# Selective scan over 16 channel states: the second channel half takes the state pairs in reverse order and reads rows of B and C that still lie in their buffers

## The chip, the cores and the metric

The kernel runs on the 8 cores of one Trainium2 chip. The metric is the device time of the slowest core, in microseconds. All cores run the same program on different data, with no traffic between them.

## The reference

The layer permutes 4096 tokens of 256 channels (two images), runs two Mamba blocks over them (one forwards, one over the flipped sequence), permutes both results back and joins them with a 1x1 convolution. What matters here is the block's selective scan, with 512 inner channels and 16 states per channel:

```
dA = exp(delta_t * A)                    # (channel, state)
h  = h * dA + (delta_t * x_t) * B_t      # B_t: one value per state
y_t = sum over states of h * C_t         # C_t: one value per state
```

`B_t` and `C_t` hang on the token and the state, not on the channel; the 512 channels all use the same rows. The order in which states and channels are worked off is free, except that each (channel, state) has its own recurrence in time.

## The kernel before

Four cores share an image. Each of them runs the whole scan of both directions for it and then makes a quarter of the output rows. A direction is cut into 8 chunks of 512 tokens; a chunk of a direction is a **unit**, and there are 16 units. Channels lie on the 128 partitions, in 4 blocks. A unit is worked off in 16 **steps**: 8 for the first channel half (blocks 0 and 1), 8 for the second (blocks 2 and 3), each step for one pair of states. So step s of a unit takes half `s // 8` and pair `s % 8`, and g = 16 n + s counts the 256 steps of the program.

A step has four tiles of 128x512 (two states by two blocks), and each engine has its part in it:

- POOL multiplies `u = delta * x` by the two B rows, one instruction of 128x2048 into a ring buffer `hb` of 5 steps (L1277). In 10 of the 16 steps of a unit (11 in two of the units) it later multiplies two of the four scanned tiles by a C row (L1207), three steps behind. It also makes `u` (L1216) and issues indirect gathers (L1225, L1234, L1248, L1253).
- ACT makes the four `dA` tiles in PSUM (L1139), saves the last column of each scan as the state (L1011, L1018), and does the work that makes the next unit.
- DVE scans the four tiles (L1342) and multiplies two of them, or all four in the remaining steps, by the C rows (L1348).
- PE transposes and sums the tiles over the states (L821), and makes the next unit's products.
- SP issues nearly all DMAs, in one program order.

**The rows.** The B and C rows of a unit are written to DRAM (`bc_scr`) by ACT, and SP reads them back broadcast over 128 partitions, two rows in one load of 512 KB: `load_b(g)` into one of `B_RING` = 2 buffers, `load_c(g)` into one of `C_RING` = 4 buffers. That is 256 + 256 loads. A buffer is `g % 2` or `g % 4`, and each has its semaphore, on which POOL and DVE wait for a count of `g // ring + 1` loads. Before it loads, SP waits until the step that last used the buffer is through: `load_b(g)` for POOL's L1277 of step g - 2, `load_c(g)` for the C multiplications of step g - 4. All waits of SP stand in the order of its program, which for each g is `load_b(g)`, `load_c(g - 1)`, then **pieces** (512 KB tiles of the permutation matrices, into a ring of 8, L610, up to four for one g), stores of normalised rows (L618), a store of `y` (L623) at s = 7 and 15, and a load of the next input (L630) at s = 12. So a wait in `load_b(g)` holds back everything behind it.

The prologue, before the first step, searches the permutation for the first tiles and makes unit 0.

Of the kernel before, what the change touches and what calls it, by code (L numbers as in the profile page):

```python
# [12 lines left out]
P = 128  # L13
# [4 lines left out]
DIN, DS, DTR, TAPS = 512, 16, 16, 4  # L18
T = 512
NCH = L // T  # L20
# [5 lines left out]
UNITS = DIRS * NCH  # L26
# [6 lines left out]
RING = 5  # L33
HALVES = 2
KH = KI // HALVES
PAIRS = DS // 2
STEPS_PER_UNIT = HALVES * PAIRS
BLOCKS = 4
B_RING, C_RING = 2, 4
# [31 lines left out]
def vector_alone(n):  # L71

    return (4, 7, 9, 12, 15) if n in (GATHER_UNITS, NCH - 1) else (1, 4, 7, 9, 12, 15)


def vector_blocks(g):
    n, s = divmod(g, STEPS_PER_UNIT)
    return BLOCKS if s in vector_alone(n) else BLOCKS - 2


def find_steps():
# [416 lines left out]
def scan_phase(nc, t, lay, y_ps, da_ps, g_ps, xt_scr, xn_scr, y_scr, bc_scr, rows, perm, perm_set, out_st, again_out, all_sems, again):  # L498
# [4 lines left out]
    def sem(of):  # L503
        return all_sems(name + of)
# [6 lines left out]
    ident, hb, x_in, x_pre, xs = lay.ident, lay.hb, lay.x_in, lay.x_pre, lay.xs  # L511
    u, y_tok, proj, state = lay.u, lay.y_tok, lay.proj, lay.state
    b_bc, c_bc, a_neg = lay.b_bc, lay.c_bc, lay.a_neg
# [26 lines left out]
    bc_out, b_ld, c_ld = sem("bc_out"), [sem(f"b_ld{i}") for i in range(B_RING)], [sem(f"c_ld{i}") for i in range(C_RING)]  # L540
# [9 lines left out]
    def took(kind, n):  # L550
        return index[kind, n] + 1

    def vector_times_c(g, b):
        return sum(vector_blocks(o) for o in range(g)) + min(b + 1, vector_blocks(g))

    def pool_times_c(g):

        return sum(vector_blocks(o) < BLOCKS for o in range(g + 1))

    def saves(g):  # L560

        return 2 * (g + 1)
# [6 lines left out]

    def state_of(g, b):  # L570
        n, s = divmod(g, STEPS_PER_UNIT)
        half, pair = divmod(s, PAIRS)
        return state[n // NCH], 2 * pair + b // 2, KH * half + b % 2

    def rows_done(i):

# [38 lines left out]
    def sync_program(sp):  # L615
# [45 lines left out]
        else:  # L661
            weights.load_x(sp, t, 0)
            weights.load_projections(sp, t, 0)
            for b in range(2):
                sp.dma_start(x_in[b], xt_scr[b].rearrange("p (k n) -> p k n", k=KD)).then_inc(x_ld[b], 16)
        def load_b(g):
            n, s = divmod(g, STEPS_PER_UNIT)
            first = 2 * (s % PAIRS)
            if s == 0:
                sp.wait_ge(bc_out, 16 * (n + 1))  # L670
            if g >= B_RING:
                sp.wait_ge(bu_ready, g - B_RING + 1)
            sp.dma_start(b_bc[g % B_RING], bc_scr[n, first:first + 2].rearrange("(o s) t -> o (s t)", o=1).to_broadcast([P, 2 * T])
                         ).then_inc(b_ld[g % B_RING], 16)

        def load_c(g):
            n, s = divmod(g, STEPS_PER_UNIT)
            first = DS + 2 * (s % PAIRS)
            if g >= C_RING:
                if pool_times_c(g - C_RING):  # L680
                    sp.wait_ge(hc_pool, pool_times_c(g - C_RING))
                sp.wait_ge(hc_vector, vector_times_c(g - C_RING, BLOCKS))
            sp.dma_start(c_bc[g % C_RING], bc_scr[n, first:first + 2].rearrange("(o s) t -> o (s t)", o=1)
                         .to_broadcast([P, 2 * T])).then_inc(c_ld[g % C_RING], 16)


        for g in range(UNITS * STEPS_PER_UNIT):
# [11 lines left out]
            n, s = divmod(g, STEPS_PER_UNIT)  # L699
# [499 lines left out]
    def gpsimd_program(pool):  # L1199
        def times_c(g):  # L1200
            first = vector_blocks(g)
            if first == BLOCKS:
                return
            h = hb[g % RING][:, first:]
            pool.wait_ge(saved, saves(g))
            pool.wait_ge(c_ld[g % C_RING], 16 * (g // C_RING + 1))
            nc.gpsimd.tensor_tensor(h, h, c_bc[g % C_RING][:, T:].unsqueeze(1).to_broadcast([P, BLOCKS - first, T]),  # L1207
                                    ALU.mult).then_inc(hc_pool, 1)

        def times_step(n, half):  # L1210
# [54 lines left out]
        for n in range(UNITS):  # L1265
            for s in range(STEPS_PER_UNIT):
                g = n * STEPS_PER_UNIT + s
                half = s // PAIRS
                if g >= C_LAG:
                    times_c(g - C_LAG)  # L1270
                pool.wait_ge(u_ready, HALVES * n + half + 1)
                pool.wait_ge(b_ld[g % B_RING], 16 * (g // B_RING + 1))
                if g >= RING:
                    pool.wait_ge(summed, g - RING + 1)
                both = u[:, KH * half:KH * (half + 1)].unsqueeze(1).to_broadcast([P, 2, KH, T])
                rows_b = b_bc[g % B_RING].rearrange("p (s t) -> p s t", s=2).unsqueeze(2).to_broadcast([P, 2, KH, T])
                nc.gpsimd.tensor_tensor(hb[g % RING].rearrange("p (s k) t -> p s k t", s=2), both, rows_b,  # L1277
                                        ALU.mult).then_inc(bu_ready, 1)
                if s == 2:
                    times_step(n, 1)  # L1280
                if n + 1 < UNITS and s == 12:
                    times_step(n + 1, 0)
                if not again:
                    if g in Z_ROWS_AT:
                        gather_z(Z_ROWS_AT[g])
                    if g in Y_ROWS_AT:
                        gather_y(Y_ROWS_AT[g])
                    if g in GATE_AT:
                        gate(GATE_AT[g])
                    for i in range(EARLY_TILES, NEYE):  # L1290
                        if FIND_AT[i] + GATHER_LATER == g:
                            if i < NT:
                                gather_x(i)
                            gather_value(i)
                    if GATHER_UNITS * STEPS_PER_UNIT <= g < GATHER_UNITS * STEPS_PER_UNIT + EARLY_TILES:
                        gather_value(g - GATHER_UNITS * STEPS_PER_UNIT)
                    if n == FLAG_UNIT and s == 2:
                        pool.wait_ge(value_got, 16 * NEYE)
                        nc.gpsimd.tensor_scalar(lay.hit, lay.vals, 1.0, None, ALU.is_equal).then_inc(hit_ready, 1)
                    if n == FLAG_UNIT and s == 10:  # L1300
                        pool.wait_ge(taken, took("flag", 0))
                        pool.wait_ge(fault_done, 1)
                        nc.gpsimd.tensor_scalar(perm[:, 0:2], lay.fault[0:1], 0.0, None, ALU.is_equal).then_inc(perm_set, 1)
# [13 lines left out]
    def vector_program(dve):  # L1317
# [25 lines left out]
                                         ALU.mult, ALU.add).then_inc(scanned, 1)  # L1343

        def times_c(g, b):
            dve.wait_ge(c_ld[g % C_RING], 16 * (g // C_RING + 1))
            dve.wait_ge(scanned, BLOCKS * g + b + 1)
            nc.vector.tensor_tensor(hb[g % RING][:, b], da_ps[:, b], c_bc[g % C_RING][:, b // 2 * T:(b // 2 + 1) * T],  # L1348
                                    ALU.mult).then_inc(hc_vector, 1)

        nc.vector.memset(x_pre[:, :, 0:PAD], 0.0).then_inc(pad_clear, 1)
# [18 lines left out]
        for n in range(UNITS):  # L1370
            front = n + 1 < UNITS
            for s in range(STEPS_PER_UNIT):
                g = n * STEPS_PER_UNIT + s
# [217 lines left out]
```

## Time and profile before

| | us |
|---|---|
| median of 3 runs | 1897.49 (1895.35 to 1903.63) |
| the profiled execution, its own time | 1895.91 |
| its span, slowest core (core 2) | 1894.1 |
| spans of the 8 cores | 1880.6 to 1894.1 |

The profiled execution's time is 1.8 us above its longest span, and 1.6 us under the median of the runs. In the profile POOL is the GpSimd engine, DVE the vector engine, ACT the scalar engine, PE the tensor engine, PEld its weight loads, SP the engine that issues DMAs; a q behind the name is the engine's sequencer.

### The profile page before, as it was taken

To read this page: it belongs to the slowest core of one execution; us is meant where nothing else is said; L and a number is where in the kernel's file an instruction comes from. 1 tells how busy PE (TensorE), PEld (TensorE's weight loads), DVE (VectorE), ACT (ScalarE), POOL (GpSimd) and SP (SyncE) were. 2 spreads that over 40 slices of the span, in tenths; PEclk is the share of its full clock that TensorE was granted. 3 is DMA by queue.
4 is the path that set the end of the run, shared out by engine and by line. 5 is a ranking of instruction groups with operands and counts; after the bars stand their busy time and mean duration, and the time that the engine had idled before them with its cause. 6 is when DMAs were issued, how large, how long until landed. Compare 5 with 4: busy or idle time off the path is not lost.

```text
span 1894.1 us, 24632 instructions; the slowest of 8 cores (1880.6 to 1894.1 us)
## 1 busy us (share of the span) xinstructions
PE 1339.8 (71%) x7554; PEld 928.1 (49%) x7554; DVE 1700.3 (90%) x1883; ACT 1425.8 (75%) x2998; POOL 1729.3 (91%) x577
## 2 busy tenths in 40 slices
PE   1776786868678686856868776767768776766565
PEld 1334545546455554534455554445455554545354
DVE  0069999999999999989999999999999999999984
ACT  3467777787778777787778878787887878787753
POOL 0088999999999999999999999999999999999993
PEclk9978887978778787877869887887978787888788
DMA  9978998788988888879888888878879898877652
GB/s 252 300 217 235 273 258 256 257 251 231 283 249 256 257 247 253 251 221 259 244 262 247 250 258 261 263 248 257 258 251 250 256 250 259 266 246 220 179 171 80
DMA packets 149885, 463.19 MB, mean 245 GB/s; under 512 B 19920, under 2 KB 41680, under 8 KB 149744
## 3 DMA queue, kind: packets, MB, share of 16 engines
q1 hardware_dynamic: 141072, 444.59, 78.8%
q0 software_dynamic: 5120, 10.52, 1.9%
q10 hardware_dynamic: 3552, 6.42, 1.0%
q8 instruction: 62, 1.02, 0.2%
q14 instruction: 79, 0.65, 0.1%
HBM read 434.20 MB, written 27.26 MB: 244 GB/s over the span
## 4 chain that ended last, share of the span: by engine, by line
POOL 45%; DMA 36%; issue 10%; PE 4%; DVE 3%; ACT 1%; SPq 1%; POOLq 0%; DVEq 0%; ACTq 0%
POOL arena L1277 35%; DMA arena<-bc_scr 34%; POOL arena L1207 6%; POOL arena L1253 1%; DVE da_ps L1342 1%; DMA arena<-spiral_dram 1%; SPq L598 1%; PE g_ps L797 1%; DVE arena L1342 1%; DVE arena L1348 1%; PE y_ps L821 1%; PE g_ps L787 1%; POOL arena L1248 1%; POOL arena L1225 1%; POOL arena L1216 1%
## 5 line engine op out<-in xcount | busy, mean ns | idle before, releaser
L1277 POOL TENSOR_TENSOR arena<-arena 128x2048 f32<-128x2048 f32 x256 | 1158.2, 4532 | 21.9 <-issue 15.8
L1342 DVE TENSOR_TENSOR_SCAN da_ps<-da_ps,arena 128x512 f32<-128x512 f32 x700 | 859.8, 1274 | 60.5 <-ACT da_ps L1139 36.9
L1139 ACT ACTIVATE da_ps<-arena 128x512 f32<-128x512 f32 x1024 | 684.3, 684 | 16.9 <-ACT arena L953 0.4
L821 PE MATMUL y_ps<-arena 128*128 128x128 f32 x4096 | 592.0, 308 | 70.2 <-POOL arena L1207 68.6
L821 PEld LDWEIGHTS y_ps<-arena 128*128 128x128 f32 x4096 | 550.1, 161 | 171.5 <-POOL arena L1207 75.7
L1348 DVE TENSOR_TENSOR arena<-da_ps,arena 128x512 f32<-128x512 f32 x700 | 444.5, 678 | 7.6 <-DMA arena<-bc_scr 7.4
L1342 DVE TENSOR_TENSOR_SCAN arena<-da_ps,arena 128x512 f32<-128x512 f32 x324 | 397.1, 1268 | 1.0 <-ACT da_ps L1139 1.0
L1207 POOL TENSOR_TENSOR arena<-arena 128x1024 f32<-128x1024 f32 x162 | 382.7, 2362 | 4.7 <-ACT arena L1018 3.8
L1011 ACT ACTIVATE arena<-da_ps 128x2 f32<-128x2 f32 x350 | 59.2, 169 | 282.0 <-DVE arena L1348 271.5
L797 PE MATMUL g_ps<-arena 128*128 128x512 f32 x512 | 231.7, 595 | 9.3 <-ACT arena L936 6.4
L988 ACT ACTIVATE arena<-arena 128x1024 f32<-128x1024 f32 x192 | 200.6, 1045 | 0.0
L787 PE MATMUL g_ps<-arena 128*128 128x512 f32 x256 | 135.5, 678 | 28.2 <-ACT arena L936 24.3
L808 PE MATMUL g_ps<-arena 16*128 16x512 f32 x128 | 98.1, 896 | 67.9 <-ACT arena L953 62.1
L739 PE MATMUL g_ps<-arena 128*128 128x2 bf16 x1536 | 48.9, 165 | 135.0 <-issue 97.4
L797 PEld LDWEIGHTS g_ps<-arena 128*128 128x128 f32 x512 | 92.0, 189 | 105.6 <-issue 93.2
L835 PE MATMUL y_ps<-arena 128*128 128x128 f32 x512 | 81.7, 322 | 63.5 <-ACT arena L1033 63.5
L739 PEld LDWEIGHTS g_ps<-arena 128*128 128x128 bf16 x1536 | 47.2, 102 | 147.2 <-issue 124.3
L803 PE MATMUL g_ps<-arena 128*48 128x512 f32 x128 | 92.7, 892 | 34.7 <-issue 34.7
L835 PEld LDWEIGHTS y_ps<-arena 128*128 128x128 f32 x512 | 76.2, 231 | 73.2 <-issue 67.7
L1248 POOL DMA_INDIRECT arena<-x_tok_dram,rows x32 | 31.6, 986 | 77.6 <-ACT arena L917 74.0
L787 PEld LDWEIGHTS g_ps<-arena 128*128 128x128 f32 x256 | 54.5, 225 | 89.7 <-issue 60.5
L1216 POOL TENSOR_TENSOR arena<-arena 128x1024 f32<-128x1024 f32 x32 | 75.5, 2360 | 17.5 <-DVE arena L1321 17.5
(97 smaller groups left out, 1005.1 us busy)
## 6 DMA issues: line engine op xcount, KB each, us to landing
arena<-bc_scr SPq DMA_DIRECT2D x512, 512.0 KB, 7.2
arena<-spiral_dram SPq DMA_DIRECT2D x216, 512.0 KB, 11.1
arena<-despiral_dram SPq DMA_DIRECT2D x64, 512.0 KB, 8.4
y_scr<-arena SPq DMA_DIRECT2D x32, 512.0 KB
xt_scr<-arena ACTq DMA_DIRECT2D x8, 512.0 KB, 6.3
xn_scr<-arena SPq DMA_DIRECT2D x32, 128.0 KB, 9.0
arena<-xt_scr SPq DMA_DIRECT2D x8, 512.0 KB, 10.5
arena<-in_proj_dram SPq DMA_DIRECT2D x2, 512.0 KB, 19.7
```

What stands on the lines that cost most here:

```text
L739: m = nc.tensor.matmul(bank[:, 0:2], high, lay.places_bf[:, b], start=(b == 0), stop=(b == NT - 1))
L787: m = nc.tensor.matmul(bank, lay.w_in[:, k, col:col + P], moving, start=(k == 0), stop=(k == KD - 1))
L797: m = nc.tensor.matmul(bank, lay.conv_diag[:, j, a], x_pre[:, j, a:a + T], start=(a == 0), stop=(a == TAPS - 1))
L808: m = nc.tensor.matmul(bank, lay.w_dt[W:W + DTR, j * P:(j + 1) * P], proj[W:W + DTR], start=True, stop=True)
L821: m = nc.tensor.matmul(sums_at(q, b % KH), hb[g % RING][:, b, q * P:(q + 1) * P], ident, is_transpose=True, start=False, stop=last, skip_g ...
L835: m = nc.tensor.matmul(sums_at(q, k), xs[n % 2][:, at, q * P:(q + 1) * P], lay.skip_diag[n // NCH][:, at], start=(k == 0 and q % 2 == 0), ...
L988: nc.scalar.activation(piece, piece, ACT.Exp, scale=-3e38, accum_out=lay.zeros[:, p.cell:p.cell + 1]).then_inc(counted, 1)
L1139: nc.scalar.activation(da_ps[:, b], delta(n, k), ACT.Exp, scale=a_neg[n // NCH][:, k, st:st + 1]).then_inc(da_ready, 1)
L1207: nc.gpsimd.tensor_tensor(h, h, c_bc[g % C_RING][:, T:].unsqueeze(1).to_broadcast([P, BLOCKS - first, T]), ALU.mult).then_inc(hc_pool, 1)
L1277: nc.gpsimd.tensor_tensor(hb[g % RING].rearrange("p (s k) t -> p s k t", s=2), both, rows_b, ALU.mult).then_inc(bu_ready, 1)
L1342: nc.vector.tensor_tensor_scan(h, da_ps[:, b], hb[g % RING][:, b], where[:, st, k:k + 1], ALU.mult, ALU.add).then_inc(scanned, 1)
L1348: nc.vector.tensor_tensor(hb[g % RING][:, b], da_ps[:, b], c_bc[g % C_RING][:, b // 2 * T:(b // 2 + 1) * T], ALU.mult).then_inc(hc_vector, 1)
```

## The change

In the second half the pairs are taken from 7 down to 0 (`pair_of`). Step 8 then uses pair 7, as step 7 did, step 9 pair 6 as step 6 did, and so on. The B rows of steps 8 and 9 and the C rows of steps 8 to 11 are still in their buffers, so `load_b` and `load_c` return at once for them: no wait and no DMA. That is 2 of 16 B loads and 4 of 16 C loads in each unit, 96 of 512 in all. Step 15 now ends on pair 0 and the next unit starts on it with other rows, so the buffer of a pair is turned round from unit to unit (`b_slot`, `c_slot`), which keeps the distance of 2 and 4 steps between the last use of a buffer and its next load. Since not every step loads, the counts that POOL and DVE wait for are taken from a table (`B_LOADS`, `C_LOADS`). The scan's states are picked by `state_of` in the new order; for each pair the two uses of one state are still 16 steps apart. Nothing is changed in what POOL, DVE, ACT and PE compute in a step.

```
+def pair_of(s):
+    return s if s < PAIRS else STEPS_PER_UNIT - 1 - s
+
+def b_slot(g):
+    n, s = divmod(g, STEPS_PER_UNIT)
+    return (pair_of(s) + n) % B_RING
+
+def c_slot(g):
+    n, s = divmod(g, STEPS_PER_UNIT)
+    slot = pair_of(s) % C_RING
+    return slot if n % 2 == 0 else C_RING - 1 - slot
+
+def loads_b(g):
+    return not PAIRS <= g % STEPS_PER_UNIT < PAIRS + B_RING
+
+def loads_c(g):
+    return not PAIRS <= g % STEPS_PER_UNIT < PAIRS + C_RING
+
+def loads_so_far(loads, slot):
+    so_far, seen = [], {}
+    for g in range(UNITS * STEPS_PER_UNIT):
+        if loads(g):
+            seen[slot(g)] = seen.get(slot(g), 0) + 1
+        so_far.append(seen[slot(g)])
+    return so_far
+
+B_LOADS, C_LOADS = loads_so_far(loads_b, b_slot), loads_so_far(loads_c, c_slot)
...
     def state_of(g, b):
         n, s = divmod(g, STEPS_PER_UNIT)
-        half, pair = divmod(s, PAIRS)
-        return state[n // NCH], 2 * pair + b // 2, KH * half + b % 2
+        return state[n // NCH], 2 * pair_of(s) + b // 2, KH * (s // PAIRS) + b % 2
...
         def load_b(g):
+            if not loads_b(g):
+                return
             n, s = divmod(g, STEPS_PER_UNIT)
-            first = 2 * (s % PAIRS)
+            first = 2 * pair_of(s)
             if s == 0:
                 sp.wait_ge(bc_out, 16 * (n + 1))
             if g >= B_RING:
                 sp.wait_ge(bu_ready, g - B_RING + 1)
-            sp.dma_start(b_bc[g % B_RING], ...
-                         ).then_inc(b_ld[g % B_RING], 16)
+            sp.dma_start(b_bc[b_slot(g)], ...
+                         ).then_inc(b_ld[b_slot(g)], 16)
         def load_c(g):
+            if not loads_c(g):
+                return
...
-            pool.wait_ge(c_ld[g % C_RING], 16 * (g // C_RING + 1))
+            pool.wait_ge(c_ld[c_slot(g)], 16 * C_LOADS[g])
...
-                pool.wait_ge(b_ld[g % B_RING], 16 * (g // B_RING + 1))
+                pool.wait_ge(b_ld[b_slot(g)], 16 * B_LOADS[g])
...
-            dve.wait_ge(c_ld[g % C_RING], 16 * (g // C_RING + 1))
+            dve.wait_ge(c_ld[c_slot(g)], 16 * C_LOADS[g])
```

## Rows read from the trace of the kernel before

**Rows 1.** The page: span, busy time of each engine, traffic with the HBM.
```profile
span 1894.1 us, 24632 instructions; the slowest of 8 cores (1880.6 to 1894.1 us)
...
PE 1339.8 (71%) x7554; PEld 928.1 (49%) x7554; DVE 1700.3 (90%) x1883; ACT 1425.8 (75%) x2998; POOL 1729.3 (91%) x577
...
HBM read 434.20 MB, written 27.26 MB: 244 GB/s over the span
```

**Rows 2.** Stretches: length, engines' busy time, granted clock, DMA share, GB/s.
```profile
98.70:196.00 97.30, 70.78 (x437) 44.76 (x438) 83.13 (x94) 69.46 (x157) 86.65 (x30) 0.81 0.84 235
...
300.00:700.00 400.00, 304.19 (x1783) 212.71 (x1783) 389.05 (x439) 313.88 (x694) 391.46 (x131) 0.80 0.84 251
...
1720.00:1800.00 80.00, 45.83 (x241) 35.42 (x239) 78.88 (x85) 57.67 (x124) 79.12 (x27) 0.77 0.63 182
```

**Rows 3.** Waits of POOL, 106 to 1843 us: waited for, us, times, longest.
```profile
POOL arena L1277 <- issue: 15.8, 18, 2.4
POOL arena L1253 <- issue: 9.7, 39, 0.3
POOL arena L1277 <- PE y_ps L821: 4.4, 2, 2.9
...
POOL arena L1277 <- DMA arena<-bc_scr: 0.9, 2, 0.7
...
POOL arena L1253 <- DMA arena<-bc_scr: 0.3, 2, 0.2
```

**Rows 4.** Waits of DVE, 106 to 1843 us.
```profile
DVE da_ps L1342 <- ACT da_ps L1139: 36.9, 24, 2.4
DVE da_ps L1342 <- POOL arena L1277: 22.9, 21, 3.1
DVE arena L1348 <- DMA arena<-bc_scr: 7.4, 2, 5.9
```

**Rows 5.** The page: the chain that ended last, shares by line.
```profile
POOL arena L1277 35%; DMA arena<-bc_scr 34%; POOL arena L1207 6%; POOL arena L1253 1%; DVE da_ps L1342 1%; DMA arena<-spiral_dram 1%; SPq L598 1%; PE g_ps L797 1%; DVE arena L1342 1%; DVE arena L1348 1%; PE y_ps L821 1%; PE g_ps L787 1%; POOL arena L1248 1%; POOL arena L1225 1%; POOL arena L1216 1%
```

**Rows 6.** The chain in order of time: start, length, what.
```profile
798.76 3.81 DMA arena<-bc_scr
...
802.59 4.18 POOL arena L1277
```

**Rows 7.** POOL in order of time: start, length, instruction.
```profile
799.90 2.38 POOL L1207 TENSOR_TENSOR arena<-arena 128x1024 f32<-128x1024 f32 x1
802.22 4.54 POOL L1277 TENSOR_TENSOR arena<-arena 128x2048 f32<-128x2048 f32 x1
```

**Rows 8.** DVE in order of time, idle time before it in brackets.
```profile
140.38 1.29 DVE L1348 TENSOR_TENSOR arena<-da_ps,arena 128x512 f32<-128x512 f32 x2 [5.87 <-DMA arena<-bc_scr]
...
221.69 1.29 DVE L1348 TENSOR_TENSOR arena<-da_ps,arena 128x512 f32<-128x512 f32 x2 [1.55 <-DMA arena<-bc_scr]
```

**Rows 9.** SP in order of time.
```profile
116.79 2.36 SPq L610 DMA_DIRECT2D arena<-spiral_dram  x4
...
125.52 0.59 SPq L683 DMA_DIRECT2D arena<-bc_scr  x1
...
178.24 0.68 SPq L683 DMA_DIRECT2D arena<-bc_scr  x1
...
210.91 0.81 SPq L683 DMA_DIRECT2D arena<-bc_scr  x1
```

**Rows 10.** Core 4, all B loads (L673).
```profile
DMA to landing us min/median/max: 3.7/6.0/11.5
```

**Rows 11.** Core 4, all C loads (L683).
```profile
DMA to landing us min/median/max: 4.7/7.1/12.4
```

**Rows 12.** L1277 by form, 300 to 700 us, then 1720 to 1800 us.
```profile
L1277 POOL TENSOR_TENSOR arena<-arena 128x2048 f32<-128x2048 f32 x59 | 266.8, 4533 | 2.0 <-issue 1.9
L1277 POOL TENSOR_TENSOR arena<-arena 128x2048 f32<-128x2048 f32 x12 | 54.3, 4530 | 0.0
```

**Rows 13.** Spans of the cores, median of the first die.
```profile
die 0 (median of its cores): 1886.8 us, clock 0.826
```

More of the change, by code:

```diff
@@ L672, in load_b @@
                 sp.wait_ge(bu_ready, g - B_RING + 1)
-            sp.dma_start(b_bc[g % B_RING], bc_scr[n, first:first + 2].rearrange("(o s) t -> o (s t)", o=1).to_broadcast([P, 2 * T])
-                         ).then_inc(b_ld[g % B_RING], 16)
+            sp.dma_start(b_bc[b_slot(g)], bc_scr[n, first:first + 2].rearrange("(o s) t -> o (s t)", o=1).to_broadcast([P, 2 * T])
+                         ).then_inc(b_ld[b_slot(g)], 16)
         def load_c(g):
+            if not loads_c(g):
+                return
             n, s = divmod(g, STEPS_PER_UNIT)
-            first = DS + 2 * (s % PAIRS)
+            first = DS + 2 * pair_of(s)
             if g >= C_RING:
@@ L682, in load_c @@
                 sp.wait_ge(hc_vector, vector_times_c(g - C_RING, BLOCKS))
-            sp.dma_start(c_bc[g % C_RING], bc_scr[n, first:first + 2].rearrange("(o s) t -> o (s t)", o=1)
-                         .to_broadcast([P, 2 * T])).then_inc(c_ld[g % C_RING], 16)
+            sp.dma_start(c_bc[c_slot(g)], bc_scr[n, first:first + 2].rearrange("(o s) t -> o (s t)", o=1)
+                         .to_broadcast([P, 2 * T])).then_inc(c_ld[c_slot(g)], 16)
         for g in range(UNITS * STEPS_PER_UNIT):
@@ L1205, in times_c @@
             pool.wait_ge(saved, saves(g))
-            pool.wait_ge(c_ld[g % C_RING], 16 * (g // C_RING + 1))
-            nc.gpsimd.tensor_tensor(h, h, c_bc[g % C_RING][:, T:].unsqueeze(1).to_broadcast([P, BLOCKS - first, T]),
+            pool.wait_ge(c_ld[c_slot(g)], 16 * C_LOADS[g])
+            nc.gpsimd.tensor_tensor(h, h, c_bc[c_slot(g)][:, T:].unsqueeze(1).to_broadcast([P, BLOCKS - first, T]),
                                     ALU.mult).then_inc(hc_pool, 1)
@@ L1275, in gpsimd_program @@
                 both = u[:, KH * half:KH * (half + 1)].unsqueeze(1).to_broadcast([P, 2, KH, T])
-                rows_b = b_bc[g % B_RING].rearrange("p (s t) -> p s t", s=2).unsqueeze(2).to_broadcast([P, 2, KH, T])
+                rows_b = b_bc[b_slot(g)].rearrange("p (s t) -> p s t", s=2).unsqueeze(2).to_broadcast([P, 2, KH, T])
                 nc.gpsimd.tensor_tensor(hb[g % RING].rearrange("p (s k) t -> p s k t", s=2), both, rows_b,
@@ L1345, in times_c @@
         def times_c(g, b):
-            dve.wait_ge(c_ld[g % C_RING], 16 * (g // C_RING + 1))
+            dve.wait_ge(c_ld[c_slot(g)], 16 * C_LOADS[g])
             dve.wait_ge(scanned, BLOCKS * g + b + 1)
-            nc.vector.tensor_tensor(hb[g % RING][:, b], da_ps[:, b], c_bc[g % C_RING][:, b // 2 * T:(b // 2 + 1) * T],
+            nc.vector.tensor_tensor(hb[g % RING][:, b], da_ps[:, b], c_bc[c_slot(g)][:, b // 2 * T:(b // 2 + 1) * T],
                                     ALU.mult).then_inc(hc_vector, 1)
```

## The prediction

> **What bounds the kernel now.** I read the busy times first, then the same by stretches, then the waits of the two busiest engines, then the chain, then the row loads themselves.
>
> The busy times name two engines, POOL with 91% of the span and DVE with 90%; the DMA moves 244 GB/s [rows 1]. Over the whole span neither is full. The stretches tell why. The scan begins at about 100 us and ends at about 1843 us. From 300 to 700 us POOL is busy for 391.5 of 400 us, 97.9%, and DVE for 389.1, 97.3%; from 1720 to 1800 us POOL has 79.1 of 80 us [rows 2]. What is missing over the whole span is the prologue and the end. So in the scan the price of anything is what it takes from or gives to POOL's 2%.
>
> The waits say what those 2% are. Over the scan POOL's largest rows are 15.8 us in 18 short waits that end on nothing shown, 9.7 us in 39 waits of at most 0.3 us ahead of the gathers of L1253, and 4.4 us for PE's sums, which free the ring `hb`. For a row load it waits 0.9 us ahead of L1277; the row of 0.3 us ahead of L1253 is one of three more of that kind, 0.7 us together [rows 3]. DVE waits 36.9 us for ACT, 22.9 us for POOL and 7.4 us for C rows, the last in two waits [rows 4]. So all that 512 row loads cost in waiting is 0.9 + 0.7 + 7.4 = 9.0 us.
>
> The chain seems to say otherwise: 34% of the span are row loads, as much as L1277 has [rows 5]. Its pieces in order of time show what that is worth. From 798.76 us it runs for 3.81 us through a row load and then at 802.59 us into L1277 [rows 6]. But POOL was busy in that time with L1207, from 799.90 us for 2.38 us, and began L1277 at 802.22 us, before the load's end [rows 7]. The chain goes back to what released an instruction, and does not see that its engine had other work until then. I take POOL's record, and not the chain's share, as the bound.
>
> **The change part by part.** It removes 96 loads of 512 KB (0.524 MB), that is 50.3 MB of 434.2 MB read [rows 1], 11.6%. In POOL, DVE, ACT and PE it removes and adds no instruction; only slots and counts differ. So there is nothing in work on an engine that bounds.
>
> *The loads taken away.* They lie behind POOL's and DVE's work, which covers them. Their waits begin only after step 8 of unit 0. The first of DVE's two waits, 5.87 us up to 140.38 us [rows 8], is for the C row of step 4 in unit 0, issued at 125.52 us, behind four pieces that went out from 116.79 us on [rows 9]: window 140.38 - 5.87 - 125.52 = 9.0 us, landed after some 14.9 us. It stands ahead of everything that the change touches, and stays. The second, 1.55 us up to 221.69 us, is for step 15 of unit 0; its load was issued at 210.91 us [rows 8, 9], so its window was 9.2 us and it took 10.8 us. That load stays too. The last C load that goes before it, that of step 11, was issued at 178.24 us [rows 9], over 32 us earlier, and no C load landed later than 12.4 us after its issue [rows 11]. So the queue was clear of it by then, and the wait should stay. The loads that are left can gain from the change 0 at the least and 9.0 - 5.87 = 3.1 us at the most. I take 1 us, nearer to nothing, for the reason just given.
>
> The Trainium skill, "DMA: Bandwidth & Descriptors", section "Latency and other measured facts", says that a transfer's fixed cost grows with the load on the HBM, with an access of 0.2 us on average and 2 us at high load. By that the remaining rows would land earlier by up to 1.8 us each, an estimate from the page. The sum would still be at most 3.1 us, since no more is waited for; no row here shows the latency itself.
>
> *SP's run ahead.* `load_b` of steps 8 and 9 held SP until POOL had finished steps 6 and 7. Now SP goes on from step 7, past `load_c` of step 7, to the pieces and stores of steps 8 and 9, and stops at `load_b` of step 10 for step 8, as before. The C row of step 7 is issued earlier, by up to one L1277 of 4.53 us [rows 12], with more window. The pieces behind it wait for ACT's counts or PE's searches of at least three steps back, and were due before step 10's rows before too, so no new wait stands in front of `load_b` of step 10. The next row load after the burst comes when three more of POOL's L1277 are through, at least 3 x 4.53 = 13.6 us after it. At 251 GB/s with the DMA 84% busy [rows 2] the DMA does about 299 GB/s when it has work, so the burst would have to exceed 4.1 MB, eight loads of 512 KB, to be in the way. C row of step 7, a store of `y`, and three pieces are five. I cost it at 0. Its bound on the bad side: a B load landed after 11.5 us at the most, 6.0 in the median [rows 10]; with a window of 9.0 to 9.2 us, as in the two cases above, that is 2.5 us in each of 16 units, 40 us.
>
> *The reversed pairs.* The distances stay at 2 and 4 steps, also over the border of two units, and a state's two uses are 16 steps apart. The steps in which DVE takes all four tiles are the same. 0 us, covered by nothing since there is nothing to cover; the only price could be a row whose buffer comes free later, and none does.
>
> Sum: the profiled execution's 1895.9 us, whose span is 1894.1 us, less 1 us, gives 1894.9 us. The median of the runs lies 1.6 us above that execution, so I predict 1896.5 us. What a measurement can tell from no change is about 0.5%, 9.5 us.
>
> **The rivals.**
>
> *The chain is right and row loads are on the path.* Then 34% of 1894.1 us is 644 us for 512 loads, and 96/512 of it is 121 us: about 1776 us. For it speaks only the chain and a DMA share of 0.84; against it, 9.0 us of waits, and POOL's record. 0.02. The Trainium skill, "Perfetto Trace Analysis", section "Identifying the Most-Contended Engine", judges the DMA by its rate over the HBM's peak and not by how long its engines are busy. With that page's peak of 358 GB/s, 244 GB/s are 68%, an estimate, under POOL's 91%, so by that rule too the chain is not believed.
>
> *The engines run quicker with less traffic.* L1277 takes 4533 ns at a DMA share of 0.84 and 4530 at 0.63 [rows 2, 12]. If that 3 ns came from the traffic, its 256 instructions would give 0.8 us even for twice this relief. To pass 0.5% POOL's 1729 us would have to shrink by 9.5 us, 0.55%, eight times as much as those 0.07%. 0.02.
>
> *The slowest core evens out.* Core 2 is 7.3 us above its die's median of 1886.8 us [rows 13], part of which are small delays by the DMA which others haven't. If all of it went, the time would be 1896.5 - 7.3 + 1 = 1890.2 us (the 1 us of the sum is part of the 7.3), still within 0.5%; with a share of the 15.8 us of short waits [rows 3] it could come to 1886. 0.09 for more than 9.5 us.
>
> *The burst makes rows late* (the other side). Place: step 10 of each unit, where the first B load behind the run ahead is due. It decides from a burst of eight loads on, or a landing of over 9 us. The four pieces at 116.79 us that made one C row land 14.9 us late in coming [rows 9] show that bursts can do this. Price: up to 2.5 us a unit, 40 us, at 1 us a unit 16 us: about 1912 us. Against it is the 13.6 us of distance. 0.06. Some 0.03 more I leave for a shift of the whole pattern by which DVE and POOL meet worse than now; DVE's waits for ACT and POOL, 59.8 us [rows 4], would have to grow by a sixth.
>
> *The change doesn't do what it says*: the loads are still made. Then the time is 1897.5 us, inside the forecast, and the bytes would tell.
>
> **How the numbers follow.** Within 0.5%, from 1888.0 to 1907.0 us: 0.78. Faster: 0.02 + 0.02 + 0.09 = 0.13. Slower: 0.06 + 0.03 = 0.09. The predicted time is that of the likeliest case. Its own bounds are 1894.4 (all 3.1 us) to 1897.5, and the runs of before spread by 8.3 us. From the other cases I take in the evened core down to 1886 and the first quarter of the late rows, 10 us, up to 1906. What is left out, the chain's 1776 us and most of the late rows, is under 2 in 10.
>
> **What would show it.** Traffic read falls to about 384 MB and L673 and L683 have 224 and 192 issues, in place of 256 each. The DMA share in 300 to 700 us falls from 0.84 to about 0.75. L1277 stays at 4.53 us, POOL at 98% in that stretch, DVE's 5.87 us wait at 140 us stands, and the one at 221 us stands or shrinks. SP issues the C row of step 7 and the pieces of steps 8 and 9 in one go. It would be wrong if POOL's waits [rows 3] went down by more than 10 us, if L1277 waited for `bc_scr` at step 10 of each unit, or if the pieces of steps 8 and 9 held SP up before the B row of step 10.

## The result and the profile after

The changed kernel takes 1913.14 us (median of 20 runs, 1900.33 to 1925.27) against 1897.2 us for the kernel before, timed beside it on the same chip. The ratio is 1.0071, interval 1.0054 to 1.0087, which is 13.5 us of 1897.2; the two medians differ by 15.9 us. The ratio leaves out two of the 20 runs, in which one half of the chip's cores was over 1% slower at a lower clock. Forecast were 1896.5 us, a range of 1886 to 1906 us and no change.

The page of the changed kernel, its slowest core (core 1), answers to [rows 1]:

```profile
span 1913.7 us, 24472 instructions; the slowest of 8 cores (1875.7 to 1913.7 us)
...
PE 1406.7 (74%) x7554; PEld 979.3 (51%) x7554; DVE 1702.0 (89%) x1883; ACT 1426.3 (75%) x2998; POOL 1729.9 (90%) x577
...
HBM read 383.87 MB, written 27.26 MB: 215 GB/s over the span
...
L1318 POOL TENSOR_TENSOR arena<-arena 128x2048 f32<-128x2048 f32 x256 | 1158.9, 4535 | 41.7 <-issue 33.3
...
L1389 DVE TENSOR_TENSOR arena<-da_ps,arena 128x512 f32<-128x512 f32 x700 | 444.1, 676 | 25.4 <-DMA arena<-bc_scr 24.9
```

The change did what it says: 50.3 MB less are read. No bounding engine does more: POOL 1729.9 us against 1729.3, DVE 1702.0 against 1700.3, and L1318 (L1277 before; all line numbers move by about 41) takes 4535 ns. All that was lost is idle time. The waits of POOL and DVE on that core, us in total, times, longest, answer to [rows 3, 4]:

```profile
POOL arena L1318 <- issue: 33.3, 28, 2.6
...
POOL arena L1318 <- DMA arena<-bc_scr: 5.4, 5, 1.4
POOL arena L1318 <- PE y_ps L862: 1.8, 2, 1.0
```

```profile
DVE da_ps L1383 <- ACT da_ps L1180: 41.3, 25, 3.6
DVE arena L1389 <- DMA arena<-bc_scr: 24.9, 16, 5.2
DVE da_ps L1383 <- POOL arena L1318: 18.5, 18, 3.2
```

From the slowest core before (core 2) to the slowest one now (core 1), DVE's waits for C rows went from 2 to 16, 7.4 to 24.9 us; POOL's waits ahead of L1318 that end on "issue" from 15.8 to 33.3 us. PE's sums hold POOL for 1.8 us, not more than before.

The place is the border of two units, where the C row of a unit's last step and the B row of the next unit's first step are issued together. Here it is on core 5, in order of time: first what SP issues, then POOL, then DVE. The loads at 1198.77 and 1199.19 us are the B row of step 0 of unit 10 and the C row of step 15 of unit 9.

```profile
1198.77 0.32 SPq L712 DMA_DIRECT2D arena<-bc_scr  x1
1199.19 0.39 SPq L724 DMA_DIRECT2D arena<-bc_scr  x1
```

```profile
1208.25 4.54 POOL L1318 TENSOR_TENSOR arena<-arena 128x2048 f32<-128x2048 f32 x1 [1.46 <-issue]
```

```profile
1210.31 1.29 DVE L1389 TENSOR_TENSOR arena<-da_ps,arena 128x512 f32<-128x512 f32 x2 [1.77 <-DMA arena<-bc_scr]
```

And how long these two loads took to land (the rows of L712 and L724 for these issues alone):

```profile
DMA to landing us min/median/max: 9.4/9.4/9.4
...
DMA to landing us min/median/max: 11.1/11.1/11.1
```

The B row landed at about 1208.2 us (1198.77 + 9.4), and POOL began within 0.1 us of it after 1.46 us of idleness: what the profile calls "issue" here is the wait for the B row. The C row landed at about 1210.3 us (1199.19 + 11.1), just when DVE began. The same two loads in the kernel before, same core, issued at 1187.98 and 1188.40 us:

```profile
DMA to landing us min/median/max: 7.2/7.2/7.2
...
DMA to landing us min/median/max: 8.0/8.0/8.0
```

There DVE did not wait, and POOL for 0.54 us. Over all 15 borders on core 5 the medians are 6.8 and 7.7 us before, 7.9 and 9.7 us after. On this core POOL's idle time ahead of its steps grew from 10.4 to 26.6 us, by 16.2, and the span by 14.7 us. Over all eight cores and by step (idle time over 0.15 us ahead of the first C multiplication of each step, added up) DVE waits 31.7 us for C rows before, 4.9 of them at step 15; after it waits 83.7 us, 57.7 at step 15. POOL's idle time ahead of its step, without the very first one, rises from 112 to 160 us, and at step 0 alone from 30 to 85 us.

The slowest core is slow for one more reason. Spans and granted clocks by core:

```profile
core 0: 1911.1 us, clock 0.770
core 1: 1913.7 us, clock 0.779
core 2: 1888.9 us, clock 0.821
core 3: 1875.7 us, clock 0.823
...
core 5: 1897.6 us, clock 0.823
```

The stretch of [rows 2] from 300 to 700 us, on core 1 and on core 2 of the changed kernel:

```profile
300.00:700.00 400.00, 321.50 (x1743) 227.40 (x1742) 384.14 (x432) 310.04 (x686) 385.15 (x130) 0.71 0.83 224
...
300.00:700.00 400.00, 303.66 (x1789) 213.79 (x1787) 387.52 (x436) 313.14 (x692) 388.85 (x131) 0.81 0.77 228
```

Cores 0 and 1 had a granted clock of 0.71 of 2.4 GHz there, a mix of the two levels 1.2 and 2.4 GHz, and most of the row waits (47.5 of the 83.7 us). On core 1 the DMA engines are busy for 0.83 of the time and move only 224 GB/s; before, 0.84 stood for 251. So a transfer takes longer there. Which of the two comes first I can't tell. But core 5, at an ordinary clock, is long too, and the experiments below show a loss with no low clock on any core as well.

### The profile page after: what moved, and what is told of

Read it like the earlier page. It is cut to its first block, busy times and chain, and to the rows that moved or that the text cites. A ratio compares the mean times of both kernels' runs of the same rounds, so it can differ in the third digit from the quotient of the medians.

```text
span 1913.7 us, 24472 instructions; the slowest of 8 cores (1875.7 to 1913.7 us)
## 1 busy us (share of the span) xinstructions
PE 1406.7 (74%) x7554; PEld 979.3 (51%) x7554; DVE 1702.0 (89%) x1883; ACT 1426.3 (75%) x2998; POOL 1729.9 (90%) x577
## 4 chain that ended last, share of the span: by engine, by line
POOL 43%; DMA 32%; issue 13%; PE 6%; DVE 3%; ACT 1%; SPq 1%; POOLq 0%; DVEq 0%; ACTq 0%
POOL arena L1318 33%; DMA arena<-bc_scr 30%; POOL arena L1248 6%; PE g_ps L838 2%; PE y_ps L862 1%; DVE da_ps L1383 1%; POOL arena L1294 1%; DMA arena<-spiral_dram 1%; PE g_ps L828 1%; PE g_ps L844 1%; SPq L635 1%; POOL arena L1257 1%; DVE arena L1389 1%; POOL arena L1266 1%; DVE arena L1383 1%
## 5 line engine op out<-in xcount | busy, mean ns | idle before, releaser
L1318 POOL TENSOR_TENSOR arena<-arena 128x2048 f32<-128x2048 f32 x256 | 1158.9, 4535 | 41.7 <-issue 33.3
L862 PEld LDWEIGHTS y_ps<-arena 128*128 128x128 f32 x4096 | 583.3, 167 | 149.8 <-issue 77.4
L862 PE MATMUL y_ps<-arena 128*128 128x128 f32 x4096 | 623.2, 320 | 41.8 <-POOL arena L1248 40.7
L1389 DVE TENSOR_TENSOR arena<-da_ps,arena 128x512 f32<-128x512 f32 x700 | 444.1, 676 | 25.4 <-DMA arena<-bc_scr 24.9
L838 PE MATMUL g_ps<-arena 128*128 128x512 f32 x512 | 260.3, 657 | 5.1 <-ACT arena L982 3.3
L828 PE MATMUL g_ps<-arena 128*128 128x512 f32 x256 | 152.1, 749 | 33.3 <-ACT arena L977 29.7
L838 PEld LDWEIGHTS g_ps<-arena 128*128 128x128 f32 x512 | 101.7, 209 | 113.6 <-issue 107.4
L876 PE MATMUL y_ps<-arena 128*128 128x128 f32 x512 | 85.6, 332 | 60.2 <-ACT arena L1074 60.0
L876 PEld LDWEIGHTS y_ps<-arena 128*128 128x128 f32 x512 | 79.6, 240 | 71.0 <-issue 65.4
L828 PEld LDWEIGHTS g_ps<-arena 128*128 128x128 f32 x256 | 59.6, 245 | 103.4 <-issue 68.4
L844 PE MATMUL g_ps<-arena 128*48 128x512 f32 x128 | 77.9, 766 | 21.9 <-issue 21.9
## 6 DMA issues: line engine op xcount, KB each, us to landing
arena<-spiral_dram SPq DMA_DIRECT2D x216, 512.0 KB, 11.1
```

What stands on the lines that cost most here:

```text
L828: m = nc.tensor.matmul(bank, lay.w_in[:, k, col:col + P], moving, start=(k == 0), stop=(k == KD - 1))
L838: m = nc.tensor.matmul(bank, lay.conv_diag[:, j, a], x_pre[:, j, a:a + T], start=(a == 0), stop=(a == TAPS - 1))
L844: m = nc.tensor.matmul(bank[0:W + DTR], lay.w_proj[:, k], xs[n % 2][:, k], start=(k == 0), stop=(k == KI - 1))
L862: m = nc.tensor.matmul(sums_at(q, b % KH), hb[g % RING][:, b, q * P:(q + 1) * P], ident, is_transpose=True, start=False, stop=last, skip_g ...
L876: m = nc.tensor.matmul(sums_at(q, k), xs[n % 2][:, at, q * P:(q + 1) * P], lay.skip_diag[n // NCH][:, at], start=(k == 0 and q % 2 == 0), ...
```

## The experiments

Each kernel but the two that hold only row loads is timed against the kernel before on the same chip. The ratio with its interval stands first; waits, landings and clocks are those of one profiled execution. Medians of landings go by the loads whose landing the profile records, which is not all of them on every core. The letters of the theories change their meaning: in the first expectation A is lateness behind bursts and B a low clock; from "Where rows lie" on, A is the distance of 32 KB between the two rows read together, B the order by itself, C something else at the border; E comes further down.

**The same kernel once more.**

> The changed kernel once more, on the chip of the three below, as their yardstick. Theory A (the row loads' lateness behind bursts costs it) and theory B (a lower granted TensorE clock on a pair of cores costs it) both expect 1.005 to 1.009 of the kernel before. B expects the cores above 1905 us to be those with a mean granted clock below 0.81, and the others to stay at 1875 to 1900 us; A expects long cores at 0.82 too.

1.0063, 1.0041 to 1.0085; 56.2 us of C waits at step 15 over eight cores. The loss repeats.

**The order alone.** All 512 rows are loaded, slots as before:

```
-    return not PAIRS <= g % STEPS_PER_UNIT < PAIRS + B_RING
+    return True          # loads_b, and loads_c alike; slots g % B_RING, g % C_RING
```

> The reversed order alone: pairs backwards in the second half, but every row is loaded, into the buffers g % 2 and g % 4 as before; traffic, waits and order of the loads are those of the kernel before. If the order costs (which state is worked off next to which, and by that the data that the engines see), the ratio is 1.005 to 1.009, as for the whole change. If it is the missing loads or the missing waits, it is 0.998 to 1.002.

1.0052, 1.0025 to 1.0078, with granted clocks of 0.819 to 0.828 on all cores of the profiled execution. DVE waits 30.8 us for C rows at step 15 and 9.5 us at step 7, over eight cores. The order is enough for the loss.

**The missing loads alone.** Forward order, the same 96 loads left out; steps 8 to 11 compute with the rows that lie in the buffers, which are those of other pairs.

```
-    return s if s < PAIRS else STEPS_PER_UNIT - 1 - s
+    return s % PAIRS
```

> The missing loads alone: the order of the pairs is that of before, and the same 96 loads with their waits are left out, so steps 8 and 9 use the B rows and steps 8 to 11 the C rows of other pairs (this part of the computation is changed). If the missing loads or waits cost, the ratio is 1.005 to 1.009 and C rows of step 15 come late by 10 us or more on some core; if the order of the pairs costs, 0.998 to 1.002.

0.9984, 0.9961 to 1.0007; 9.8 us of waits at step 15. Fewer loads cost nothing and give next to nothing.

**SP's waits put back.** The changed kernel, in which SP waits ahead of a load that it skips, as it did before.

```
             if not loads_b(g):
+                sp.wait_ge(bu_ready, g - B_RING + 1)
                 return
...
             if not loads_c(g):
+                if pool_times_c(g - C_RING):
+                    sp.wait_ge(hc_pool, pool_times_c(g - C_RING))
+                sp.wait_ge(hc_vector, vector_times_c(g - C_RING, BLOCKS))
                 return
```

> The changed kernel with SP's waits for steps 8 and 9 (B) and 8 to 11 (C) put back, without their loads. It tells the run ahead of SP from the missing traffic. If the run ahead costs (pieces that go out in a burst behind the C row of step 7), the ratio falls to 0.998 to 1.002 and the C row of step 7, which takes 10 to 11 us to land in the changed kernel, takes 7 to 8. If the missing traffic itself or the clock costs, it stays at 1.005 to 1.009.

1.0071, 1.0043 to 1.0098. The C row of step 7, which the run ahead had made land later (10.0 us in place of 7.2, but DVE needs it only 14.9 us after its issue), is back at 6.1 us; step 15 stays at 9.3, and DVE still waits 32.4 us there. The run ahead isn't the cause.

**Where rows lie.** What is left is what the order changes outside the engines: which places of `bc_scr` are read together. One load reads one place of 4 KB, the two rows of a pair, 128 times. A unit takes 64 KB: pairs 0 to 7 of B, then of C from 32 KB on. SP issues B(g) and 0.4 us later C(g - 1). Before, that is 28 KB (7 places) within a half, 60 KB (15 places) at step 8, and at the border C of pair 7 at 60 KB beside the next unit's B at 64 KB, 1 place. In the changed kernel it is 7 and 9 places, and at the border C of pair 0 at 32 KB beside 64 KB: 8 places. Padding moves that and nothing else:

```
-        bc_scr = nc.dram_tensor("bc_scr", (UNITS, W, T), F32).ap()
+        bc_scr = nc.dram_tensor("bc_scr", (UNITS, W + 2, T), F32).ap()
...
-                act.dma_start(bc_scr[n], proj[0:W]).then_inc(bc_out, 16)
+                act.dma_start(bc_scr[n, 0:W], proj[0:W]).then_inc(bc_out, 16)
```

> The changed kernel, with the scratch tensor of the B and C rows padded: each unit has 34 rows of 2 KB instead of 32, so units lie 68 KB apart instead of 64. Order, loads and arithmetic are those of the changed kernel. In it the C row of step 15 (pair 0, 32 KB into its unit) and the B row of the next unit's step 0 (pair 0, 64 KB on) lie 32 KB apart and are read at the same time; in the kernel before they lay 4 KB apart. Theory A (two broadcast loads side by side from places 32 KB apart slow each other): the border distance is now 36 KB, the C row of step 15 lands in about 7.5 us instead of 9 to 9.5 us, VectorE's waits for C rows at step 15 over the eight cores fall from 56 us to about 5 to 10 us, and the time is that of the kernel before within 0.3% (ratio 0.998 to 1.003). Theory B (the order itself, by its data or by the engines' timing, costs the time): nothing moves, 56 us and ratio 1.005 to 1.008.

1.0002, 0.9987 to 1.0016. No wait at step 15 on any core. On core 5 the border loads land after 6.3 and 7.1 us (medians of 15). DVE's and POOL's rows on its slowest core:

```profile
DVE arena L1389 <- DMA arena<-bc_scr: 5.0, 4, 3.2
```

```profile
POOL arena L1318 <- issue: 12.3, 13, 2.9
```

**The same distance in the forward kernel.** The kernel before, units 92 KB apart, border distance 32 KB.

```
-        bc_scr = nc.dram_tensor("bc_scr", (UNITS, W, T), F32).ap()
+        bc_scr = nc.dram_tensor("bc_scr", (UNITS, W + 14, T), F32).ap()
```

> The kernel before, forward order and all 512 row loads, with only the unit stride of the scratch tensor changed, from 64 KB to 92 KB. So the C row of step 15 (pair 7, 60 KB into its unit) and the next unit's B row of step 0 lie 32 KB apart, as they do in the changed kernel. Theory A (distance of 32 KB): the C row of step 15 lands in about 9 us instead of 7.3 us, VectorE's waits for C rows at step 15 over eight cores rise from 5 us to 30 to 60 us, ratio 1.004 to 1.008, without any reversal. Theory B (the order costs the time): 1.000 plus or minus 0.003 and 5 us.

1.0080, 1.0054 to 1.0106, all clocks of the profiled execution 0.816 to 0.830: the loss without the change. Its slowest core, DVE, then POOL, against 7.4 and 15.8 us in [rows 3, 4]:

```profile
DVE arena L1348 <- DMA arena<-bc_scr: 12.2, 11, 5.6
```

```profile
POOL arena L1277 <- issue: 26.6, 25, 2.4
```

**32 KB at nearly all steps.** The kernel before with a gap of 4 KB ahead of the C rows.

```
-            first = DS + 2 * (s % PAIRS)
+            first = DS + 2 + 2 * (s % PAIRS)    # units W + 2 rows apart, rows written by two DMAs
```

> The kernel before with the C rows moved 4 KB up in each unit (a gap of 4 KB between B and C rows, units 68 KB apart): now the B row of step g and the C row of step g-1, which are issued together, lie 32 KB apart within each half of a unit (14 of 16 steps), and 4 KB apart at the border of units, 64 KB apart at step 8. The write of the rows is two DMAs instead of one. Theory A: the C rows of nearly all steps land some 2 us later than before (7.3 us to about 9), VectorE's waits for C rows appear at many steps (over 100 us over eight cores), and the time is over 1.01 of before. Theory B: 1.000 plus or minus 0.003.

1.0067, 1.0044 to 1.0089, less than theory A had it. The C row of step 0 lands after 10.3 us in place of 7.7, but that of step 2 after 7.7 in place of 7.3, that of step 14 after 7.3 in place of 7.0. DVE's waits are spread over twelve steps, 67.6 us.

**Reversed, all loads, units padded.** As the order alone, with `W + 2`: 9 places at the border, still 8 at step 8.

> The reversed order with all 512 row loads made, as in an earlier run (ratio 1.0052, VectorE's waits for C rows over eight cores 31 us at step 15 and 9.5 us at step 7), with units 68 KB apart instead of 64. This changes the distance of the C row of step 15 and the next B row from 32 to 36 KB, but leaves the C row of step 7 and the B row of step 8 (both pair 7) 32 KB apart. Theory A: the waits at step 15 fall to under 10 us, those at step 7 stay at about 10 us, ratio 1.001 (0.998 to 1.004). Theory B: 31 us, 9.5 us and 1.005.

The waits at step 15 went from 30.8 us to none, as expected, but those at step 7 rose from 9.5 to 34.3 us, where about 10 were expected, and the ratio is 1.0053, 1.0033 to 1.0074, where 1.001 was. The intervals don't tell one bad turn in a unit from two (1.0052).

**Reversed, all loads, never 32 KB.** C rows moved up by 8 KB, units 84 KB apart: 9 places in the first half, 10 at step 8, 11 in the second half and at the border.

```
-            first = DS + 2 * pair_of(s)
+            first = DS + 4 + 2 * pair_of(s)    # units W + 10 rows apart
```

> The reversed order with all 512 row loads, with a gap of 8 KB between the B and C rows of a unit and units 84 KB apart: the rows read at the same time lie 36 KB (first half), 40 KB (step 8), 44 KB (second half) and 44 KB (border of units) apart, never 32. Reversed with the tight layout (32 KB at both turns) gave 1.0052, with 32 KB at step 8 alone 1.0053 and VectorE's waits for C rows of step 7 of 34 us over eight cores. Theory A (distance): waits at steps 7 and 15 under 5 us each, the C row of step 7 lands in about 7.3 us, ratio 1.000 plus or minus 0.003. Theory B (the turn in the order costs by itself at step 8, by data or timing): 34 us at step 7 and 1.005 stay.

1.0084, 1.0055 to 1.0114. Step 7 now has 63.6 us of waits at a distance of 40 KB, 10 places; step 15, with 11, has 3.3 us. So 32 KB isn't the rule, and theory A as I had put it fell. The new theory E: an even number of 4 KB places is bad. Three runs and a measurement of the loads by themselves were made for it.

**Pairs of loads alone, first time.**

```
+            sp.wait_ge(ld, all loads so far)
+            sp.dma_start(b, row_scr[at:at + 1].to_broadcast([P, 2 * T])).then_inc(ld, 16)
+            sp.dma_start(c, row_scr[at + away:at + away + 1].to_broadcast([P, 2 * T])).then_inc(ld, 16)
```

> Only pairs of broadcast row loads, nothing of the reference's computation (the output is ones). On each of the 8 cores one queue issues two loads of one 4 KB DRAM row to 128 partitions, 0.4 us apart as in the kernel, waits for both, and goes on. The second row lies 4, 16, 28, 32, 36 or 64 KB above the first or 4, 28, 32, 36 or 64 KB below it, at 12 places each; three phases: nothing else, beside a stream of 512 KB loads one at a time, beside a stream of 512 KB stores. Theory A (two such loads side by side from places 32 KB apart slow each other whatever else goes on): the second load lands 1.5 to 2.5 us later at 32 KB in either direction than at 28 or 36 KB (in the kernels 9 to 9.5 us against 7.3), in all three phases. Theory A2 (they slow each other only where another stream keeps the memory busy, which would explain why 32 KB within a unit cost little in an earlier run): no difference in the first phase, 1.5 us or more beside loads or stores. Theory C (the distance is not the cause but stands for something else of the kernel at the unit's border): no difference over 0.5 us in any phase. For 64 KB Theory A gives the same as for 32 KB.

With nothing else going on, the second load lands after 5.0 us at 1 place up or 7 down, 5.7 to 5.8 at 7 or 9 up and 1 or 9 down; at even distances 5.2 to 6.2 in the median, and between 4.8 and 8.7 from place to place. Distance matters, but theory A's 1.5 to 2.5 us at 8 places did not show: 8 places up is at 5.7 us like 7 and 9, and the worst was 4 places up with 6.2. All even distances together have a median of 5.7 us against 5.2 for the odd ones; beside a stream of loads it is 7.0 against 6.5, beside a stream of stores 7.0 against 6.6.

**4 places and 9 places in the forward kernel, 10 in the changed one.** The same edit of the tensor's shape, with `W + 6`, `W + 16` and, in the changed kernel, `W + 4`.

> The kernel before, forward order and all row loads, unit stride of the scratch tensor 76 KB: the C row of step 15 and the next unit's B row of step 0 lie 16 KB apart, which is four rows of 4 KB. Theory E (the load of a C row is slowed when the row read beside it lies an even number of 4 KB rows away, whatever the number): the C row of step 15 lands in about 9 us, VectorE waits 30 us or more for C rows at step 15 over eight cores, ratio 1.004 to 1.008, as with 32 KB (37.4 us, 1.0080). Theory A (32 KB alone): as before, under 8 us of waits there and 1.000 plus or minus 0.003.

1.0098, 1.0061 to 1.0135, somewhat more than expected; 52.6 us at step 15.

> The kernel before with a unit stride of 96 KB: border distance 36 KB, nine rows of 4 KB. It is the control of the run with 92 KB (border distance 32 KB, ratio 1.0080): nearly the same spread of the scratch tensor. Theories A and E both: the C row of step 15 lands in about 7.3 us, under 8 us of waits there, ratio 1.000 plus or minus 0.003. A theory by which a larger scratch tensor or any change of stride costs: 1.005 or more.

0.9998, 0.9977 to 1.0019; 1.8 us. So it isn't the wider spread of the tensor.

> The changed kernel with units 72 KB apart: border distance 40 KB, ten rows of 4 KB. With 64 KB units (distance 32 KB) it was 1.0071 and with 68 KB units (36 KB, nine rows) 1.0002. Theory E (even number of rows): slow as with 32 KB, 40 to 60 us of VectorE's waits at step 15 over eight cores and a ratio of 1.004 to 1.008. Theory A (32 KB alone): as with 68 KB units, under 8 us and 1.000 plus or minus 0.003.

1.0063, 1.0037 to 1.0090; 62.1 us. Here cores 2 and 3 had the low clock (0.782, 0.785). All border runs together; waits and idle time are sums over eight cores of one profiled execution, in us:

| kernel | order, loads | border, places | C(15) lands, median | DVE waits at step 15 | POOL idle at step 0 | ratio |
|---|---|---|---|---|---|---|
| before | forward, all | 1 | 7.4 | 4.9 | 30 | 1 |
| missing loads alone | forward, fewer | 1 | 7.8 | 9.8 | 44 | 0.9984 |
| `W + 16` | forward, all | 9 | 7.5 | 1.8 | 19 | 0.9998 |
| changed, `W + 2` | reversed, fewer | 9 | 7.4 | 0 | 30 | 1.0002 |
| order alone | reversed, all | 8 | 9.1 | 30.8 | 68 | 1.0052 |
| changed | reversed, fewer | 8 | 8.9 | 57.7 | 85 | 1.0071 |
| `W + 14` | forward, all | 8 | 9.0 | 37.4 | 56 | 1.0080 |
| `W + 6` | forward, all | 4 | 9.2 | 52.6 | 49 | 1.0098 |
| changed, `W + 4` | reversed, fewer | 10 | 9.6 | 62.1 | 76 | 1.0063 |

The low clock is a rival for part of the loss, since it comes more often with late rows: 9 of 12 executions of the changed kernel, timed once more, have a core under 0.80, against 7 of 26 of the kernel before on that chip. So take only the executions in which no core is under 0.80, in both kernels. Their medians give ratios of 0.9984 to 0.9998 for the borders of 1 and 9 places in the table, and of 1.0040 (the changed kernel), 1.0049, 1.0061, 1.0069 and 1.0080 for those of 4, 8 and 10. Each goes by 3 to 10 executions of the experiment. So the loss is there without the low clock. In the changed kernel part of it comes together with the low clock: 7 of its first 20 runs have no core under 0.80, and their median is 1903.6 us against 1913.1 for all 20. How much of the loss the low clock itself makes stays open. The padded kernel with one bad turn, at step 8, has 1.0028.

The same executions show something else. The metric is the slowest core, and even borders drive the two cores of a neighbouring pair (0 and 1, 2 and 3, and so on) apart: their spans differ by 12.2 to 14.8 us in the median for borders of 4, 8 and 10 places, and by 5.2 to 6.9 us for the experiments with 1 and 9; the kernel before itself has 5.8 to 8.6 us from chip to chip. With the even distance at step 8 alone it is 6.9 us for 8 places and 13.3 for 10, the latter from two executions. What passes between the two cores wasn't tested.

**All distances from 1 to 17 places**, with the same pair of loads. Here odd and even distances also have different buffers and semaphores, which they have not in the kernels above.

> Only pairs of broadcast row loads, as in the earlier run of this kind (the output is ones): the second row lies 1 to 17 rows of 4 KB above or below the first, at eight places, in a mixed order; tiles are named odd or even by that number. First with nothing else, then beside a stream of 512 KB loads. The earlier run gave 5.0 us for 4 KB above and 28 KB below, 5.7 for the other odd numbers, and 5.2 to 6.2 us with single places up to 8.7 us for even ones. Theory E: the second load's median over the even distances is 0.5 us or more above that over the odd ones, and its longest ones 2 us or more above. Theory A: 32 KB alone stands out. Theory C (distance does not matter): odd and even agree within 0.2 us.

Core 2, second loads (L139 for odd, L143 for even distances), first with nothing else, then beside the stream of 512 KB loads:

```profile
DMA to landing us min/median/max: 4.4/4.9/6.7
...
DMA to landing us min/median/max: 4.9/6.5/9.2
```

```profile
DMA to landing us min/median/max: 4.7/6.7/10.9
...
DMA to landing us min/median/max: 5.3/8.1/12.7
```

Over all eight cores, with 1152 odd and 1024 even trials in each phase, the medians are 4.98 and 6.26 us alone, 6.76 and 7.90 us beside other loads. Beside them 3% of the odd ones land later than 9 us, and 26% of the even ones. In the kernel DVE is ready for the C row of step 15 some 9.7 us after its issue, which is the row's window, and POOL for the B row of step 0 after 6.7 us, where B rows landed at the borders in 6.5 us before and in 6.9 us in the changed kernel. So a delay of 1 or 2 us moves a tail over an edge. Beside other loads every even distance from 2 to 16 places has its median above 7.5 us, every odd one at 7.0 us or less; without them they overlap (13 places up 5.7 us, 14 up 5.4). Theory E holds, theories A and C don't. The delay in the kernels, 7.4 to 9.0 us and more, is larger than the 1.1 us here.

## Why the prediction was wrong

- *"The reversed pairs ... 0 us, covered by nothing since there is nothing to cover"*: this step failed. It looked at buffers, distances in steps and which engine multiplies, not at the addresses which the two loads issued together read. The order alone costs 1.0052, and with a pad of 4 KB behind each unit the whole change costs nothing that can be measured (1.0002). The term stood at 0 us; what it hid is a C row that lands 1.5 us later at the border, 57.7 us of DVE's waits there over eight cores in place of 4.9, and 85 us of POOL's in place of 30.
- *All that row loads cost in waiting is 9.0 us*: this was read too low. I took POOL's 15.8 us on "issue" [rows 3] for waits on nothing. On cores 4 to 7 of the kernel before, where the landings of B rows are recorded, 40.7 us of POOL's idle time ahead of L1277 are put down to "issue", and 40.6 of them end within 0.25 us after the B row lands. So rows were no load far from the edge, and the rival that they come late deserved more than its 0.06. The sign was there in [rows 8, 9]: at step 15 a window of 9.2 us against landings of up to 12.4 us [rows 11]. That figure is core 4's alone; the prediction used it as a bound for core 2, where by its own working one C row took 14.9 us. And it priced late B rows with the windows of C rows, 9.0 to 9.2 us, where the B row of step 0 has 6.7.
- *The loads taken away, -1 us*: right within what can be measured (0.9984 and, with the pad, 1.0002). The 5.87 us wait at 140 us stands (5.21 us at 139.8 us on core 1); the one at 221 us did not stay but grew, to 2.18 us, as it is the first border.
- *SP's run ahead, 0*: right. With its waits put back the ratio is 1.0071, as without. No row is late at step 10, and SP issued that step's B row within 0.1 us after POOL's step 8 in every unit.
- *The rival on the other side*, 1912 us at 1 us a unit, has the right time by luck: its place was step 10 and its cause the burst. Its "shift of the pattern" by which waits for ACT and POOL grow by 10 us is not it either: they are 59.8 us before and after.
- *What would show it*: 384 MB, L1318 at 4.53 us, and a DMA share of 0.77 on core 2 came as said. POOL at 98% did not on core 1: 385.15 of 400 us, 96.3%. None of the three signs named for being wrong appeared. They watched only the mechanisms that I had thought of.
- *The chain isn't the bound*: right. With 96 loads fewer it still gives rows 30%, and the time with the pad doesn't move.

What stays open: why even distances hurt at the turns of a unit and only little between (1.0067 with 32 KB at 14 of 16 steps). At both turns the `y` store and a piece are issued some us ahead, which a test would have to move; it wasn't tried. Beside a stream of stores the pairs of loads alone lost no more to even distances (0.3 us) than beside loads (0.5 us). Also open is why a pair of cores often has the low clock with the late rows, and why the two cores of a pair drift apart. And what in the memory tells even from odd isn't shown. The Trainium skill, "DMA: Bandwidth & Descriptors", section "Latency and other measured facts", tells of copies that fall to half their rate when the rows of a tile lie 4 MiB apart, and are whole again with 4 KiB more; it takes channels of the HBM hit in step as the reason, as an inference. The runs here agree in the cure, 4 KiB more, at distances of 8 to 64 KB; the cost is 1.1 to 1.3 us a load in the loads alone and 1.5 to 2.2 us in the kernels.

No version beat both kernels: the two padded to an odd distance at the border stand at 0.9998 and 1.0002, and 0.9984, whose interval holds 1 (0.9961 to 1.0007), belongs to a kernel that computes with other rows. Rows that don't bound give nothing when they are left out.

## What to carry to other kernels

When a change alters only the order of work, list which addresses its transfers then read together; a scratch tensor whose rows are read by two concurrent loads is worth one run with a pad of one row. A wait on "issue" should be compared with the landings of the transfers that its engine needs before it is taken for nothing. And where a load's window is near its median landing, count the tail: 1.1 us of median turned 3% of loads later than 9 us into 26%.

## What the runs showed of the hardware

- Two broadcast loads of 4 KB places, issued 0.4 us apart: the second lands after 4.98 us when the places are an odd number of 4 KB apart and 6.26 us when it is even; beside a stream of 512 KB loads 6.76 and 7.90 us, with single ones of 13.9 us.
- The first of the two suffers as well: 4.1 us (odd) against 4.5 us (even) over eight cores without other traffic, and 4.0 against 4.9 us on core 2.
- In the scan kernels an even distance between the two rows read together at the border (4, 8 or 10 places) goes with spans of neighbouring cores that differ by 12.2 to 14.8 us, an odd one (1 or 9) with 5.2 to 8.6 us.
- A wait for a DMA can stand in the waits as "issue" where the landing wasn't tied to it: 0.1 us between landing and start showed what it was.
